# Counts of groups in SBUF read a tile ahead, and a sorting phase on both partition sides with bf16 one-hots

## The edit

The counts of groups go to an SBUF tile instead of a DRAM tensor, and every engine but GpSimd reads the count of the next tile in the third group of the present one. The first phase keeps counts for four of its eight streams on partitions 0 to 63 and for the other four on 64 to 127, with the selections likewise in two PSUM banks; the one-hots are built from bf16 keys against a bf16 table, with the stream as the innermost index. After the histogram a pair of matmuls brings the two halves together. The three projection biases are cut into three bf16 pieces each, pass through DRAM, and are added by one bf16 matmul. Comparisons for the next step come after the ranks, and the first of three projections leaves PSUM earlier.

```diff
-    n_groups = nc.dram_tensor("n_groups", [1, NT + 1], I32, kind="Internal").ap()
+    bias_rows = nc.dram_tensor("bias_rows", [3, 3 * C], BF16, kind="Internal").ap()
...
+        counts = sb("counts", [1, NT + 1], I32)[:, :]
...
-        count_ps = bank[0][0:HI, :]
-        sel_ps = [bank[1], bank[6]]
+        hist_ps = bank[3][0:HI, :]
+        count_ps = bank[0][:, 0:SIDE * LO]
...
         def load_count(eng, t):
 
-            return eng.value_load(n_groups[0:1, bass.ds(t, 1)], min_val=3, max_val=NBLK)
+            return eng.value_load(counts[0:1, bass.ds(t, 1)], min_val=3, max_val=NBLK)
+
+        def count_after(eng, t):
+
+            return load_count(eng, eng.snap(nc.s_assert_within(t + 1, 1, NT, ...)))
...
-                sp.dma_start(bias3[:, w * C:(w + 1) * C], b.rearrange("(a n) -> a n", a=1)).then_inc(S["weights_loaded"], 16)
+                sp.dma_start(bias_c[:, w, :], b.rearrange("(p k) -> p k", p=P)).then_inc(S["weights_loaded"], 16)
...
+                sp.wait_ge(S["bias_cut"], 1)
+                for w in range(3):
+                    sp.dma_start(bias_rows[:, w * C:(w + 1) * C].rearrange("i (p k) -> p i k", p=P), bias_cut[:, :, w, :]).then_inc(S["bias_out"], 16)
...
-                sp.dma_start(hib[b], chunk_hi[bass.ds(st, 1), :].broadcast_to([HI, STREAMS * P])).then_inc(SRCB[b], 16)
+                for side in range(2):
+                    of = slice(side * SIDE * P, (side + 1) * SIDE * P)
+                    sp.dma_start(hib[b][side * HI:(side + 1) * HI, :], chunk_hi[bass.ds(st, 1), of].broadcast_to([HI, SIDE * P])).then_inc(SRCB[b], 16)
...
             def one_hots(b, c0):
 
-                dve.tensor_tensor(hi_oh[b][:, :, :], hi_f[:, bass.ds(c0, STREAMS)].unsqueeze(2).broadcast_to([P, STREAMS, HI]),
-                                  iota_f[:, 0:HI].unsqueeze(1).broadcast_to([P, STREAMS, HI]), ALU.is_equal)
-                return dve.tensor_tensor(lo_oh[b][:, :, :], lo_f[:, bass.ds(c0, STREAMS)].unsqueeze(2).broadcast_to([P, STREAMS, LO]),
-                                         iota_f[:, 0:LO].unsqueeze(1).broadcast_to([P, STREAMS, LO]), ALU.is_equal)
+                dve.tensor_tensor(hi_oh[b][:, :, :], hi_b[:, bass.ds(c0, STREAMS)].unsqueeze(1).broadcast_to([P, HI, STREAMS]),
+                                  bins[:, 0:HI, :], ALU.is_equal)
+                return dve.tensor_tensor(lo_oh[b][:, :, :], lo_b[:, bass.ds(c0, STREAMS)].unsqueeze(1).broadcast_to([P, LO, STREAMS]),
+                                         bins[:, :, :], ALU.is_equal)
...
             dve.wait_ge(S["hist_done"], 1)
-            dve.tensor_copy(hist[:, :, :].rearrange("h s l -> h (s l)"), count_ps)
+            dve.tensor_copy(hist_f, count_ps).then_inc(S["hist_in"], 1)
+            dve.wait_ge(S["hist_turned"], 1)
+            dve.tensor_copy(hist[:, :, :].rearrange("h s l -> h (s l)"), hist_ps)
...
-                dve.tensor_scalar(hitT[b], hib[b], part_f[0:HI, 0:1], None, ALU.is_equal).then_inc(S["hit_ready"], 1)
+                dve.tensor_scalar(hitT[b], hib[b], side_f[:, 0:1], None, ALU.is_equal).then_inc(S["hit_ready"], 1)
...
+                if stage == 2:
+                    dve.reg_mov(coming, count_after(dve, t))
                 if stage < 3:
...
+            dve.reg_mov(coming, load_count(dve, 0))
             with tiles(dve) as t:
-                dve.reg_mov(count, load_count(dve, t))
+                dve.reg_mov(count, coming)
...
             def count(b):
-                for s in range(STREAMS):
-                    last = pe.matmul(count_ps[:, s * LO:(s + 1) * LO], hi_oh[b][:, s, :], lo_oh[b][:, s, :],
-                                     start=False, stop=True, skip_group_check=True)
+                for s in range(SIDE):
+                    for side in range(2):
+                        last = pe.matmul(count_ps[side * HI:(side + 1) * HI, s * LO:(s + 1) * LO], hi_oh[b][:, :, side * SIDE + s],
+                                         lo_oh[b][:, :, side * SIDE + s], start=False, stop=True, skip_group_check=True)
...
-                    for s in range(STREAMS):
-                        last = pe.matmul(sel_ps[b][:, s * LO:(s + 1) * LO], hitT[b][:, s * P:(s + 1) * P],
-                                         table_sb[:, s * LO:(s + 1) * LO], start=True, stop=True)
+                    for s in range(SIDE):
+                        for side in range(2):
+                            rows = slice(side * HI, (side + 1) * HI)
+                            last = pe.matmul(wide_ps[b][:, side, s * LO:(s + 1) * LO], hitT[b][rows, s * P:(s + 1) * P],
+                                             table_sb[rows, s * LO:(s + 1) * LO], start=True, stop=True)
...
-                    pe.matmul(qkv_ps[w][:, :], ones[:, :], bias3[:, w * C:(w + 1) * C], start=True, stop=False)
+                    pe.matmul(qkv_ps[w][:, :], ones_bf[:, :], bias_bf[:, w * C:(w + 1) * C], start=True, stop=False)
```

More of the change, by code:

```diff
@@ L19 @@
 STREAMS = 8
+SIDE = STREAMS // 2
 REC = 12
@@ L57, in layer_kernel @@
     assert HT == 8 and FOLD == 4 and D % FOLD == 0 and NT > 1
-    assert L < 1 << 15
+    assert L < 1 << 15 and 2 * HI == P
     assert SPI % 2 == 0 and SPI * NT == STEPS and (NBLK * GROUP) % (P * PADN) == 0 and NT % 2 == 0
@@ L90, in layer_kernel @@
         edge_sb = early(COLS * HEADS)
-        src_f, hi_f, lo_f = (early(COLS) for _ in range(3))
+        src_f, hi_f = (early(COLS) for _ in range(2))
+        hi_b, lo_b = (early(COLS // 2).bitcast(BF16) for _ in range(2))
         int_a, int_b, dst_i = (early(COLS).bitcast(I32) for _ in range(3))
@@ L94, in layer_kernel @@
         srcb = [early(STREAMS * P // 2).bitcast(I16) for _ in range(2)]
-        hib_at = pos_a[0]
-        hib = [early(STREAMS * P // 2).bitcast(I16)[0:HI, :] for _ in range(2)]
-        hib_rest = region_a[HI:P, hib_at:pos_a[0]]
+        hib = [early(SIDE * P // 2).bitcast(I16) for _ in range(2)]
         qx_row, kv_row = early(2 * C), early(2 * C)
@@ L162, in layer_kernel @@
         part_f = sb("part_f", [P, 1])
+        side_i = sb("side_i", [P, 1], I32)
+        side_f = sb("side_f", [P, 1])
+        ones_bf = sb("ones_bf", [3, P], BF16)
         ident = sb("ident", [P, P])
@@ L233, in load_count @@
         def load_count(eng, t):
-            return eng.value_load(n_groups[0:1, bass.ds(t, 1)], min_val=3, max_val=NBLK)
+            return eng.value_load(counts[0:1, bass.ds(t, 1)], min_val=3, max_val=NBLK)
+        def count_after(eng, t):
+            return load_count(eng, eng.snap(nc.s_assert_within(t + 1, 1, NT, skip_runtime_bounds_check_because="t is a tile")))
         def tiles(eng):
@@ L280, in _ @@
             sp.dma_start(row_key.rearrange("(h l) -> h l", h=HI), key_w[:, :]).then_inc(S["info_out"], 16)
+            with nc.allow_non_contiguous_dma(reason="pieces of three vectors, once"):
+                sp.wait_ge(S["bias_cut"], 1)
+                for w in range(3):
+                    sp.dma_start(bias_rows[:, w * C:(w + 1) * C].rearrange("i (p k) -> p i k", p=P), bias_cut[:, :, w, :]).then_inc(S["bias_out"], 16)
             sp.wait_ge(S["info_out"], 32)
@@ L324, in _ @@
             sp.wait_ge(S["ng_out"], 16)
-            ring, since, need, n_resets = (sp.alloc_register(f"sp_{name}") for name in ("ring", "since", "need", "resets"))
+            ring, since, need, n_resets, count, coming = (
+                sp.alloc_register(f"sp_{name}") for name in ("ring", "since", "need", "resets", "count", "coming"))
             for r in (ring, since, need, n_resets):
@@ L346, in arrived @@
                 sp.reg_mov(ring, (r + 1) % RING)
+            sp.reg_mov(coming, load_count(sp, 0))
             with tiles(sp) as t:
-                n = load_count(sp, t)
-                with sp.Fori(0, n) as i:
+                sp.reg_mov(count, coming)
+                with sp.Fori(0, sp.snap(count, min_val=3, max_val=NBLK)) as i:
                     with sp.If(sp.snap(ring) < 1):
@@ L357, in _ @@
                             arrived(2)
+                    with sp.If(sp.snap(i) == 1):
+                        sp.reg_mov(coming, count_after(sp, t))
         @block.gpsimd
@@ L612, in _, with keep @@
                 last.then_inc(S["z1_sb"], 1)
+                rows = (qx_row[:, 0:C], kv_row[:, 0:C], kv_row[:, C:2 * C])
+                def keep(w):
+                    act.wait_ge(S["qkv_done"], it * 3 + w + 1)
+                    act.activation(rows[w], qkv_ps[w][:, :], ACT.Copy, scale=SCALE if w == 0 else 1.0).then_inc(S["qkv_sb"], 1)
                 for j in range(1, SPI):
@@ L615, in _ @@
                     fill(j)
[L617 to L620, removed]
+                    if j == 2:
+                        act.wait_ge(S["qkv_out"], it * 32)
+                        keep(0)
+                for w in range(1, 3):
+                    keep(w)
             act.drain()
@@ L625, in _ @@
             act.wait_ge(S["ng_out"], 16)
```

(62 more changed lines are left out.)

47 lines of the change are left out of this document (29 added, 18 removed).

## What the kernel has to compute

```python
def _sparse_attention(z, row, col, bias, Wq, bq, Wk, bk, Wv, bv, Wo, bo):
    q = (z @ Wq + bq).reshape(L, H, D)
    k = (z @ Wk + bk).reshape(L, H, D)
    v = (z @ Wv + bv).reshape(L, H, D)
    scale = 1.0 / jnp.sqrt(jnp.asarray(D, z.dtype))
    scores = jnp.einsum('ehd,ehd->eh', q[row], k[col]) * scale + bias
    m = jax.ops.segment_max(scores, row, num_segments=L)
    p = jnp.exp(scores - m[row])
    ssum = jax.ops.segment_sum(p, row, num_segments=L)
    alpha = p / ssum[row]
    out = jax.ops.segment_sum(alpha[:, :, None] * v[col], row, num_segments=L)
    return out.reshape(L, C) @ Wo + bo
z = _ln(x, ln1_g, ln1_b)
x = x + _sparse_attention(z, src, dst, edge_attr_8, Wq, bq, Wk, bk, Wv, bv, Wo, bo)
z = _ln(x, ln2_g, ln2_b)
ff = jax.nn.silu(z @ W1 + b1) @ W2 + b2
return _layernorm(x0 + x + ff)     # x0: the layer's input
```

## Baseline

| | before |
|---|---|
| median of three runs | 3915.18 us (3913.43 to 3916.3) |
| the profiled execution, time / span | 3922.95 us / 3921.2 us |
| PE, PEld busy | 77%, 59% |
| DVE, ACT, POOL busy | 70%, 44%, 67% |
| 0 to 100 us: PE / DVE / POOL busy | 47.88 / 93.45 / 6.50 us |
| 600 to 1000 us: PE / DVE / POOL busy, granted clock | 296.78 / 291.04 / 302.00 us, 0.73 |
| 1750 to 3850 us: PE / DVE / POOL busy, granted clock | 1753.18 / 1455.05 / 1454.02 us, 0.94 |
| gather of k and v rows, L498 POOL | x1160, 1157 ns each |
| scatter of records, L385 POOL | x1024, 1010 ns each |
| share of the chain that ended last: DVEq L235 | 3% |

### One profiled run, no edit

The page is one execution under the profiler, slowest core; times in us unless marked ns, Lnnn a source line. Parts: engine busy times, 40 slices in busy tenths (PEclk is TensorE's granted clock), DMA queues, the critical chain, the costliest instruction groups (busy, mean ns, idle before and its releaser), DMA issues.

```text
span 3921.2 us, 82087 instructions
## 1 busy us (share of the span) xinstructions
PE 3018.7 (77%) x18783; PEld 2327.7 (59%) x18783; DVE 2741.3 (70%) x6413; ACT 1743.4 (44%) x6426; POOL 2628.9 (67%) x2550
## 2 busy tenths in 40 slices
PE   4477777767777776477788878878888888888888
PEld 3344444444444444466677767767767676777775
DVE  9877767767777775465667767767667676766765
ACT  0011211211111121355666666666766666666664
POOL 0077777777777777677777776677766666666660
PEclk9987767767777776788999999999999899999999
DMA  6032322332232233766787787787787777777770
GB/s 257 34 85 73 89 76 71 84 77 76 75 88 76 73 78 78 273 233 229 243 272 277 246 282 269 258 270 276 231 270 249 262 253 263 247 259 261 242 253 28
DMA packets 273795, 719.21 MB, mean 183 GB/s; under 512 B 83219, under 2 KB 83411, under 8 KB 273510
## 3 DMA queue, kind: packets, MB, share of 16 engines
q0 software_dynamic: 211776, 585.54, 45.4%
q1 hardware_dynamic: 61990, 133.38, 11.4%
HBM read 717.02 MB, written 72.96 MB: 201 GB/s over the span
## 4 chain that ended last, share of the span: by engine, by line
PE 29%; POOL 19%; issue 18%; DVE 10%; DMA 9%; ACT 7%; DVEq 6%; ACTq 2%; POOLq 1%; SPq 0%; PEld 0%; PEldq 0%
POOL records L385 15%; PE bank L1245 11%; DMA records<-region_c,pos_i 6%; ACT region_c L667 6%; PE bank L1313 5%; PE bank L1303 5%; POOL region_a L498 3%; DVEq L235 3%; PE bank L1263 2%; PE bank L1288 2%; DVE region_c L929 2%; DVE region_c L779 2%; PE bank L1273 1%; DVE region_c L878 1%; DMA region_a<-kv,cols 1%
## 5 line engine op out<-in xcount | busy, mean ns | idle before, releaser
L498 POOL DMA_INDIRECT region_a<-kv,cols x1160 | 1342.4, 1157 | 515.1 <-issue 433.5
L385 POOL DMA_INDIRECT records<-region_c,pos_i x1024 | 1034.5, 1010 | 529.3 <-issue 514.7
L667 ACT ACTIVATE region_c<-region_a,pr 128x64 f32 x4640 | 1154.9, 336 | 33.3 <-issue 33.3
L929 DVE TENSOR_TENSOR region_c<-region_a,region_c 128x1024 f32 x580 | 674.6, 1221 | 348.1 <-issue 251.0
L1245 PE MATMUL bank<-ident,region_c 128*128 128x128 f32 x4640 | 648.3, 299 | 286.6 <-DVE region_c L929 279.7
L1245 PEld LDWEIGHTS bank<-ident,region_c 128*128 128x128 f32 x4640 | 614.9, 199 | 316.0 <-issue 298.5
L1263 PE MATMUL bank<-ident,region_c 128*128 128x128 f32 x4640 | 569.5, 276 | 76.5 <-ACT region_c L667 76.5
L1263 PEld LDWEIGHTS bank<-ident,region_c 128*128 128x128 f32 x4640 | 517.5, 144 | 110.1 <-ACT region_c L667 110.1
L1189 PE MATMUL bank<-region_c 64*128 64x64 f32 x2048 | 338.9, 332 | 204.5 <-issue 173.6
L1189 PEld LDWEIGHTS bank<-region_c 64*128 64x128 f32 x2048 | 320.3, 243 | 291.9 <-issue 252.1
L597 ACT COPY region_c<-region_a 128x64 f32 x128 | 32.3, 253 | 997.7 <-DMA records<-region_c,pos_i 997.7
(11 more groups left out here) (160 smaller groups left out, 3282.1 us busy)
## 6 DMA issues: line engine op xcount, KB each, us to landing
region_a<-srcT SPq DMA_DIRECT2D x128, 256.0 KB
region_a<-kv,cols POOLq DMA_INDIRECT x1160, 5.7
region_a<-hiT SPq DMA_DIRECT2D x128, 128.0 KB
x_rows<-region_c SPq DMA_DIRECT2D x32, 512.0 KB
records<-region_c,pos_i POOLq DMA_INDIRECT x1024
kv<-region_a SPq DMA_DIRECT2D x32, 512.0 KB
records<-region_c SPq DMA_DIRECT2D x32, 480.0 KB, 14.6
region_a<-in_x_dram SPq DMA_DIRECT2D x32, 256.0 KB, 4.0
```

What stands on the lines that cost most here:

```text
L385: pool.indirect_dma_start(records, bass.IndirectOffsetOnAxis(ap=pos_i[j % 2][:, s:s + 1], axis=0), rec_w[j % 2][:, s, :], None).then_inc(S ...
L498: pool.indirect_dma_start(KV[r][:, s, :], None, kv, bass.IndirectOffsetOnAxis(ap=cols[r][:, s:s + 1], axis=0), bounds_check=L - 1, oob_is_ ...
L667: last = act.activation(vw[:, s, of], v_part[:, s, C + hd * D:C + (hd + 1) * D], ACT.Copy, scale=pr[:, s + 1, hd:hd + 1])
L929: last = dve.tensor_tensor(prods[:, of, :], kv_in[:, of, 0:C], q.unsqueeze(1).broadcast_to([P, 2, C]), ALU.mult)
```

## Timing with the edit

Run time went down by 3.0%.

The changed kernel takes 3800.22 us (median of 8 runs, 3795.73 to 3805.06) against 3916.69 us before (8 runs): a ratio of 0.9701, 95% interval 0.969 to 0.9711, or 116 us less. The profiled execution has a span of 3797.4 us, 123.8 us less than before.

What follows compares the result with a forecast made beforehand. Three stretches were taken as bounds: VectorE's count reads at tile borders, VectorE's one-hots in the histogram, GpSimd's scatters in the placement loop. 3915 - 90 - 51 + 6 = 3780 us, range 3720 to 3845 us.

Steps and rivals of the forecast that it cites:

- The reads of counts: Second phase, tile borders: VectorE's reads of group counts from DRAM, 118 us of the chain, moved to SBUF: 90 us less.
- the discount: Second phase: 90 us taken off, not 118, because GpSimd, busy over 85% of it, would meet some freed time with late gathers.
- The histogram: At the start: bf16 one-hots at about 0.35 us make a step 0.8 us, held up by TensorE as much: 51 us less.
- 6 us added behind it: Behind the histogram: its new turn, the cut of the biases and their way through DRAM add about 6 us in series.
- The strongest way to a slower kernel: Histogram and scatters: 16-byte stride and VectorE's faster mode cost 51 and 102 us, about 3980 us; slower given 0.05.
- The placement loop: Scatters at a 1.26 us pitch fill nearly the whole loop; VectorE's and TensorE's savings are off the path: 0 us, within 15.

## Afterwards

### Why the prediction was right in its total, and wrong in two of its terms

**Outcome and main causes.** The time fell from 3917 to 3800 us, 116 us; 3780 us had been forecast, with 3720 to 3845 us as the range. Two parts carry the result. The bf16 one-hots are worth about 88 us: with them alone put back to f32 the kernel took 3891.0 us, the start 42.5 us longer and the placement loop 52.3 us. The counts of groups in SBUF are worth about 46 us: added alone to the kernel before they gave 3874.05 us against 3919.0 us on the same chip. The rest of the new first phase (both partition sides, the biases through DRAM, the other order on VectorE) takes back about 17 us by difference; no run has it alone.

**The reads of counts were forecast at 90 us less; they gave 46.** The forecast took the 118 us that the chain of waits has on these reads (3% of it) and left 90, because GpSimd, busy for over 85% of the phase, would be late with some gathers. The reading of the chain was right: at each border VectorE's queue stood in two DRAM loads, 3.0 us for the tensor's address and 1.25 us for the value, now one load of 0.3 us. The step that failed is the discount, 118 down to 90 us: its reason was right in kind and much too small. Right behind the read lay an almost finished wait for x rows, which GpSimd fetches after the second group's gathers. It was 15 us in the whole phase before and became 159 us, while VectorE's pauses at the reads fell by 141 us. With the x rows fetched a group earlier the kernel took 3778.55 us, and VectorE waited 107 us for output rows to leave instead; with those sent a group earlier too it took 3763.32 us, and the wait for gathered rows had grown from 34 to 168 us. GpSimd's rate of gathers is the bound behind all of them: in that last run it was busy or in its 0.30 us gap after a DMA for 96% of the time from 1700 to 3600 us, against 88% before the change. A gather took 1.25 us on average there and 0.99 us where nothing disturbed it. That the reads now happen a group or more ahead added nothing: read from SBUF as the tile begins, the kernel took 3789.9 us. For the loads, the Trainium skill, "Runtime: NRT & Kernel Launch", section "The ~15µs preamble/postamble breakdown", gives about 1.3 us for a load of registers from HBM; the trace agrees for the value (1.25 us median) and shows 3.0 us for the address load ahead of it.

**The histogram was forecast at 51 us less, with 6 us added behind it; measured 43 less and 7 added.** A bf16 one-hot follows the next at 0.35 us instead of 0.60 us, as forecast. The forecast left TensorE's eight matmuls at 0.64 us; they took 0.73 us, VectorE and TensorE wait for each other in turn, and a step takes 0.86 us, not 0.80. The strongest way to a slower kernel had named the cause, the one-hots that TensorE reads with a step of 16 bytes: on contiguous ones, to the same two partition sides, the eight took 0.43 us. It had the size wrong, a step of 1.6 us.

**The placement loop was forecast at no change, within 15 us; it fell by 34 us.** The forecast took the loop as 1,024 scatters at a pitch of 1.26 us and VectorE's work as off the path. GpSimd does issue almost without a pause, but 1.26 us is the pitch of an undisturbed scatter; the loop before had 1368.0 us / 1,024 = 1.34 us. VectorE's f32 one-hots, with two inputs from SBUF, lengthen the scatters beside them. The f32 one-hots put back made the loop 52.3 us longer, 49.7 of it in the scatters' own durations. Two more such instructions a step, whose output nobody reads, made it 43.6 us longer, 33.5 of it in the durations. The change removed this load, and other parts of it gave back 18.5 us of the loop. The strongest way to a slower kernel had expected VectorE to slow the scatters too, but with the wrong sign: by the bf16 form, by 0.1 us each. On that, the Trainium skill, "GPSIMD Engine Reference", section "Key points", says that GpSimd and VectorE share SBUF interfaces and contend when a VectorE instruction runs in a two-port performance mode or has two SBUF inputs. Both forms of the one-hots have two; the runs show it for f32 (0.67 us each) and hardly for bf16 (0.42 us each, scatters that met one and no other such instruction 0.97 us against 0.96 us). Whether the data type, the bytes read or the shorter time makes that difference was not taken apart. Nor do two inputs seem to be needed, by the overlaps: scatters that met the comparison of the high keys, with one tensor from SBUF, took 1.09 us in the changed kernel, and 1.14 us with the f32 one-hots back.

**That the total held is luck, because the errors cancel:** 36 us too much for the counts in the trace's terms (90 against 54), 34 us too little for the loop, 9 us too much at the start (45 against 36).

### What to carry to other kernels

Keep loop counts that engines read into registers in SBUF: here 0.3 us a read against 4.25 us for address and value from DRAM, and then reading them ahead isn't needed. Before pricing the removal of a wait, ask what stands right behind it with almost no slack; here three further waits of VectorE stood in line behind the reads (x rows, output rows, gathered rows), all for something that GpSimd issues. When GpSimd's indirect DMAs set the pace, compare their mean duration with their shortest, and sort them by the instructions that they overlap: here most of the difference lay in scatters beside a few VectorE instructions, and part of it was won by changing instructions that are themselves off the path.

### What the runs showed of the hardware

- A VectorE instruction of 128 x 512 with two f32 inputs from SBUF slows GpSimd's indirect DMAs beside it, from 0.955 us to 1.13 us on average and as much as 1.50 us in the kernel before. Two more a step in 128 steps (256 instructions) cost the loop 43.6 us, 0.17 us each. The same instruction with two bf16 inputs hardly did: 0.97 us.
- A VectorE comparison of 128 x 512 int16 from SBUF with a number for each partition, f32 out (0.48 us), did it with one such input: scatters that met it and no one-hot took 1.09 us on average after the change. This is read from overlaps; no run removes it.
- A register load from a DRAM tensor was two loads on each engine, of its address (median 3.0 us on VectorE) and of its value (1.25 us); from SBUF one of 0.305 us.
- Bf16 one-hots in which eight streams alternate are read by TensorE with a step of 16 bytes; eight matmuls with such operands, written to two partition sides in turn, took 0.73 us, and with contiguous operands to the same two sides 0.43 us. Contiguous and on one side they took 0.64 us.
